# The order of the work within each turn of a transformer block that runs attention and MLP interleaved

**Trace summary.** The page is one execution under the profiler, slowest core; times in us unless marked ns, Lnnn a source line. Parts: engine busy times, 40 slices in busy tenths (PEclk is TensorE's granted clock), DMA queues, the critical chain, the costliest instruction groups (busy, mean ns, idle before and its releaser), DMA issues. The chain is left out here.

```text
span 974.1 us, 21998 instructions
## 1 busy us (share of the span) xinstructions
PE 799.3 (82%) x8545; PEld 697.2 (72%) x8545; DVE 521.3 (54%) x1095; ACT 413.0 (42%) x819; POOL 522.9 (54%) x1168
## 2 busy tenths in 40 slices
PE   5807996877769888987998898889979877969998
PEld 1407995666659777887987787778869767968565
DVE  4891646444744475557357545735753463553444
ACT  0424675434336535552554364356436524222220
POOL 1424564574782748575666758575677637800000
PEclk9955998978969988988899798989979997979998
DMA  6652002210230105112311411141131203111412
GB/s 201 210 128 25 1 0 64 20 13 8 15 60 7 11 8 111 9 11 46 75 10 9 107 9 14 20 98 10 12 58 13 14 3 60 10 25 28 155 67 87
DMA packets 54739, 44.64 MB, mean 46 GB/s; under 512 B 24264, under 2 KB 52556, under 8 KB 54578
## 3 DMA queue, kind: packets, MB, share of 16 engines
q1 hardware_dynamic: 52530, 40.96, 22.9%
q10 hardware_dynamic: 2112, 2.36, 0.7%
HBM read 27.70 MB, written 9.32 MB: 38 GB/s over the span
## 5 line engine op out<-in xcount | busy, mean ns | idle before, releaser
L778 PE MATMUL ring_ps<-hm_parts,w_hi 128*128 128x256 f32 x576 | 129.7, 316 | 36.9 <-DVE hm_rest L898 24.4
L778 PEld LDWEIGHTS ring_ps<-hm_parts,w_hi 128*128 128x128 f32 x576 | 102.8, 219 | 40.7 <-DVE hm_rest L898 25.8
L1241 DVE TENSOR_TENSOR g_lo<-g,g_hi 128x512 fp32r<-128x512 f32 (+1 forms) x80 | 51.6, 660 | 141.8 <-ACT g_hi L1146 141.5
L778 PE MATMUL ring_ps<-ha_parts,wqk_hi 128*128 128x512 f32 x256 | 90.9, 439 | 5.0 <-DVE ha_rest L898 4.6
L1400 PE MATMUL ring_ps<-w_hi,g_hi 128*128 128x288 f32 x288 | 86.4, 300 | 0.4 <-DVE g_lo L1241 0.4
L1402 PE MATMUL ring_ps<-w_hi,g_lo 128*128 128x288 f32 x288 | 85.4, 296 | 0.0
L1401 PE MATMUL ring_ps<-w_lo,g_hi 128*128 128x288 f32 x288 | 85.4, 296 | 0.0
L833 POOL TENSOR_TENSOR ln_rstd<-ln_var_eps,minus_half 128x4 f32<-128x4 f32 x16 | 16.3, 1018 | 124.7 <-DVE ln_var_eps L829 124.5
L1109 ACT ACTIVATE prob<-prob 128x1024 f32<-128x1024 f32 x32 | 33.9, 1060 | 74.1 <-DVE prob L1192 74.0
L854 PE MATMUL ring_ps<-ident,ln_xn 128*128 128x128 f32 (+1 forms) x192 | 39.3, 384 | 31.7 <-DVE ln_xn L842 26.4
L778 PE MATMUL ring_ps<-hm_parts,w_lo 128*128 128x256 f32 x288 | 64.0, 307 | 0.0
(11 more groups left out here) (235 smaller groups left out, 2214.2 us busy)
## 6 DMA issues: line engine op xcount, KB each, us to landing
gate<-gates SPq DMA_DIRECT2D x32, 288.0 KB, 5.8
pivot_rows<-elim SPq DMA_DIRECT2D x64, 64.0 KB, 3.7
x<-in_x_dram ACTq DMA_DIRECT2D x4, 576.0 KB, 6.8
mid<-x SPq DMA_DIRECT2D x4, 576.0 KB, 7.7
x<-in_x_dram SPq DMA_DIRECT2D x4, 576.0 KB, 4.0
x_back<-mid SPq DMA_DIRECT2D x4, 576.0 KB, 7.0
out_dram<-x SPq DMA_DIRECT2D x4, 576.0 KB, 3.0
out_dram<-x_back SPq DMA_DIRECT2D x4, 576.0 KB, 3.0
```

What stands on the lines that cost most here:

```text
L778: mm = pe.matmul(out, held, streamed, start=(i == 0), stop=(i == len(terms) - 1))
L1241: dve.tensor_tensor(lo, g32[:, j % 2, 0:len(fs) * HT], hi.bitcast(F32), ALU.subtract).then_inc(g_lo_done, 1)
```

**Old kernel.**

| | before |
|---|---|
| median of three runs | 980.94 us (980.61 to 980.98) |
| the profiled execution, its time | 976.0 us |
| its span | 974.1 us |
| mean granted TensorE clock | 0.887 of full speed |
| busy: TensorE products | 799.3 us (82%) |
| busy: VectorE | 521.3 us (54%) |
| busy: ScalarE | 413.0 us (42%) |
| busy: GpSimd | 522.9 us (54%) |

**Computes.**

```python
def _L0_cond_ref(x, c, W_qkv, b_qkv, W_proj, b_proj, W_fc1, b_fc1, W_fc2, b_fc2, W_ada, b_ada):
    ada = jax.nn.silu(c) @ W_ada + b_ada
    shift_msa, scale_msa, gate_msa, shift_mlp, scale_mlp, gate_mlp = jnp.split(ada, 6, axis=-1)
    h = _modulate(_layernorm(x), shift_msa, scale_msa)      # h * (1 + scale) + shift
    x = x + gate_msa * _attention(h, W_qkv, b_qkv, W_proj, b_proj)
    h = _modulate(_layernorm(x), shift_mlp, scale_mlp)
    mlp = jax.nn.gelu(h @ W_fc1 + b_fc1, approximate=True) @ W_fc2 + b_fc2
    return x + gate_mlp * mlp

def _L1_cond_ref(x, cond, P, W, b):
    U, _ = jnp.linalg.qr(P)
    R = _rotation(cond, W, b)                               # expm of a skew matrix, one for each sequence
    z = jnp.einsum('btn,nd->btd', x, U)
    z_rot = jnp.einsum('btd,bde->bte', z, R)
    return x + jnp.einsum('btd,nd->btn', z_rot - z, U)
```

**Change tried.** In every slot the same instructions are issued in another order, and `ring_jobs` and the loops of all four engines follow it. The transposes of the attention output move ahead of the first MLP chunk in turn 0. q is projected ahead of the probability transposes and k behind them. The residual of the projection moves ahead of VectorE's part of the third chunk in turn 0, with the statistics of the MLP's LayerNorm right behind it; its normalize moves into turn 1, its transposes to the end of turn 1, ahead of the third chunk, and its high and low parts to an earlier place in turn 2. GpSimd's program stays as it is.

```diff
--- before.py
+++ after.py
@@ -951,17 +951,17 @@
         return [("fc2", mg, 2 * half + p) for p, fs in steps if fs[0] == 0]
 
     for g, t in SLOTS:
+        if t == 0 and 1 <= g <= GROUPS:
+            jobs += [("ot", g - 1, k) for k in range(3)]
         jobs += chunk(g, t, 0)
+        if t == 1 and g + 1 < GROUPS:
+            jobs += [("ln", (ATTENTION, g + 1), k) for k in range(3)]
+        if turn_after(g, t, 2):
+            jobs += [("q",) + turn_after(g, t, 2)]
         if g < GROUPS:
             jobs += [("pt", g, t, i) for i in range(2)]
-        if t == 0 and 1 <= g <= GROUPS:
-            jobs += [("ot", g - 1, k) for k in range(3)]
-        if t == 1 and g + 1 < GROUPS:
-            jobs += [("ln", (ATTENTION, g + 1), k) for k in range(3)]
-        if t == 2 and 1 <= g <= GROUPS:
-            jobs += [("ln", (MLP, g - 1), k) for k in range(3)]
         if turn_after(g, t, 2):
-            jobs += [("q",) + turn_after(g, t, 2), ("k",) + turn_after(g, t, 2)]
+            jobs += [("k",) + turn_after(g, t, 2)]
         if g < GROUPS:
             jobs += [("o", g, t, w) for w in range(2)]
         jobs += chunk(g, t, 1)
@@ -969,6 +969,8 @@
             jobs += [("proj", g - 1, p) for p in range(GP)]
         if t == 3 and g + 1 < GROUPS:
             jobs += [("v", g + 1, p) for p in range(GP)]
+        if t == 1 and 1 <= g <= GROUPS:
+            jobs += [("ln", (MLP, g - 1), k) for k in range(3)]
         jobs += chunk(g, t, 2)
     return jobs
 
@@ -1087,9 +1089,12 @@
                 ring.wait_full(act, job)
                 act.copy(tile[:, t % 2, :], ring.bank(job)[:]).then_inc(ring.free_of(job), 1)
 
-            def take_qk(at):
+            def take_q(at):
                 if at:
                     take(("q",) + at, q_t, at[1])
+
+            def take_k(at):
+                if at:
                     take(("k",) + at, k_t, at[1])
 
             def take_v(g, p):
@@ -1147,23 +1152,26 @@
                                    ).then_inc(ring.free_of(job), 1)
 
             norm.high(act, (ATTENTION, 0))
-            take_qk((0, 0))
+            take_q((0, 0))
+            take_k((0, 0))
             act.wait_ge(v_begun, 1)
             for p in range(GP):
                 take_v(0, p)
             exponential((0, 0))
-            take_qk((0, 1))
+            take_q((0, 1))
+            take_k((0, 1))
             act.wait_ge(st.rotation_kept, 32)
 
             for g, t in SLOTS:
+                if t == 0 and 1 <= g <= GROUPS:
+                    o_high(g - 1)
                 gelu(g, t, 0)
+                if t == 2 and 1 <= g <= GROUPS:
+                    norm.high(act, (MLP, g - 1))
+                take_q(turn_after(g, t, 2))
                 if g < GROUPS:
                     take_prob_t(g, t)
-                take_qk(turn_after(g, t, 2))
-                if t == 0 and 1 <= g <= GROUPS:
-                    o_high(g - 1)
-                if t == 2 and 1 <= g <= GROUPS:
-                    norm.high(act, (MLP, g - 1))
+                take_k(turn_after(g, t, 2))
                 gelu(g, t, 1)
                 if t == 1 and g + 1 < GROUPS:
                     norm.high(act, (ATTENTION, g + 1))
@@ -1257,35 +1265,35 @@
             softmax_max((0, 0))
 
             for g, t in SLOTS:
+                if t == 0 and 1 <= g <= GROUPS:
+                    o_low(g - 1)
                 low(g, t, 0)
                 residual2(g, t, 0)
                 if t == 0 and g + 1 < GROUPS:
                     norm.normalize(dve, (ATTENTION, g + 1))
-                if t == 0 and 1 <= g <= GROUPS:
-                    o_low(g - 1)
                 if t == 1 and g + 1 < GROUPS:
                     norm.scale_up(dve, (ATTENTION, g + 1))
                     norm.shift_by(dve, (ATTENTION, g + 1))
                 if t == 2 and 1 <= g <= GROUPS:
                     norm.scale_up(dve, (MLP, g - 1))
                     norm.shift_by(dve, (MLP, g - 1))
+                    norm.low(dve, (MLP, g - 1))
                 if g < GROUPS:
                     take_o(g, t)
+                if t == 1 and 1 <= g <= GROUPS:
+                    norm.normalize(dve, (MLP, g - 1))
                 if t == 1 and g + 1 < GROUPS:
                     norm.low(dve, (ATTENTION, g + 1))
-                if t == 2 and 1 <= g <= GROUPS:
-                    norm.low(dve, (MLP, g - 1))
                 low(g, t, 1)
                 residual2(g, t, 1)
                 softmax_max(turn_after(g, t, 1))
-                low(g, t, 2)
-                residual2(g, t, 2)
                 if t == 0 and 1 <= g <= GROUPS:
                     for p in range(GP):
                         residual(("proj", g - 1, p), gate, gate_in, added)
-                if t == 1 and 1 <= g <= GROUPS:
+                    dve.wait_ge(added, g * GP)
                     norm.statistics(dve, (MLP, g - 1))
-                    norm.normalize(dve, (MLP, g - 1))
+                low(g, t, 2)
+                residual2(g, t, 2)
                 if t == 3 and g + 2 < GROUPS:
                     if g + 2 >= XR:
                         dve.wait_ge(x_in, 16 * (g + 2 - XR + 1))
@@ -1293,15 +1301,14 @@
 
         @block.tensor
         def _(pe):
-            def project_qk(at):
+            def project_qk(name, at):
                 if not at:
                     return
-                for n, name in enumerate("qk"):
-                    job = (name,) + at
-                    ring.wait_free(pe, job)
-                    c = (n * T + at[1]) * P
-                    product(pe, ring.bank(job)[:], ha, slice(0, TG), (st.wqk_hi, st.wqk_lo, st.wqk_r),
-                            slice(c, c + P), True).then_inc(ring.full_of(job), 1)
+                job = (name,) + at
+                ring.wait_free(pe, job)
+                c = ("qk".index(name) * T + at[1]) * P
+                product(pe, ring.bank(job)[:], ha, slice(0, TG), (st.wqk_hi, st.wqk_lo, st.wqk_r),
+                        slice(c, c + P), True).then_inc(ring.full_of(job), 1)
 
             def project_v(g, pairs):
                 for p in pairs:
@@ -1416,26 +1423,27 @@
             norm.transposes(pe, (ATTENTION, 0))
             pe.wait_ge(ones_set, 3)
             norm.wait_acts(pe, (ATTENTION, 0))
-            project_qk((0, 0))
+            project_qk("q", (0, 0))
+            project_qk("k", (0, 0))
             score((0, 0), 0)
             project_v(0, range(2))
             score((0, 0), 1)
             project_v(0, range(2, GP))
-            project_qk((0, 1))
+            project_qk("q", (0, 1))
+            project_qk("k", (0, 1))
 
             for g, t in SLOTS:
+                if t == 0 and 1 <= g <= GROUPS:
+                    transpose_o(g - 1)
                 chunk(g, t, 0)
+                if t == 1 and g + 1 < GROUPS:
+                    norm.transposes(pe, (ATTENTION, g + 1))
+                if t == 2 and g + 1 < GROUPS:
+                    norm.wait_acts(pe, (ATTENTION, g + 1))
+                project_qk("q", turn_after(g, t, 2))
                 if g < GROUPS:
                     transpose_prob(g, t)
-                if t == 0 and 1 <= g <= GROUPS:
-                    transpose_o(g - 1)
-                if t == 1 and g + 1 < GROUPS:
-                    norm.transposes(pe, (ATTENTION, g + 1))
-                if t == 2 and 1 <= g <= GROUPS:
-                    norm.transposes(pe, (MLP, g - 1))
-                if t == 2 and g + 1 < GROUPS:
-                    norm.wait_acts(pe, (ATTENTION, g + 1))
-                project_qk(turn_after(g, t, 2))
+                project_qk("k", turn_after(g, t, 2))
                 if g < GROUPS:
                     weigh_v(g, t)
                 score(turn_after(g, t, 1), 0)
@@ -1445,6 +1453,8 @@
                     project(g - 1)
                 if t == 3 and g + 1 < GROUPS:
                     project_v(g + 1, range(GP))
+                if t == 1 and 1 <= g <= GROUPS:
+                    norm.transposes(pe, (MLP, g - 1))
                 chunk(g, t, 2)
```

**Forecast.** TensorE, busy 82% of the span, was taken to bound the layers stage, with only its idle time to gain. Gains of 17 us (five middle groups), 12 (last two) and 5 (first two) sum to about 34: 947 us, range 925 to 965.

**Effect.** New time over old: 0.9691, so faster.

| | before | after |
|---|---|---|
| median | 980.96 us (980.61 to 984.58) | 948.98 us (947.72 to 960.26) |
| ratio to before | | 0.9691, 95% interval 0.9614 to 0.9769 |
| span of the profiled execution | 974.1 us | 945.8 us |
| mean granted TensorE clock | 0.887 | 0.898 |
| busy: TensorE products | 799.3 us (82%) | 786.6 us (83%) |

The kernel became 32 us faster. Both profiled executions run the same 8545 products, so the 12.7 us less of busy time are products that ran at a higher clock, not fewer ones.

What follows compares the result with a forecast made beforehand.

Steps and rivals of the forecast that it cites:

- the five groups with both norms: Middle groups: 3.3 + 3.0 + 2.1 + 1.6 us removed, 3.6 + 2.9 added, net about 3 to 4 each, 17 us together.
- the residual priced at its wait: TensorE's wait for the banks of the projection's residual, 12.9 us in all, counted as removed at 1.6 us per group.
- GpSimd holds the root: MLP root waits for GpSimd's four elimination steps; TensorE waits some 3.6 us anew in each of five groups.
- ScalarE's high parts hold the transposed probabilities: Turn 2: high parts before q and the probabilities give TensorE a new wait of 2.9 us per group, 20 in all.
- The move of the MLP's LayerNorm: Earlier statistics and normalize remove 3.3 + 3.0 us of TensorE waits per middle group, and add 3.6 + 2.9 us.
- Output transposes first: Turn 0: TensorE's wait for the output transposes' banks, 14.6 us in all, counted as removed at 2.1 us per group.
- q ahead of the probabilities: First two groups: fewer TensorE waits for the probabilities, about 5 us gained.
- The last groups: Last two groups, where GpSimd has no second root: about 12 us gained.
- The way to the other side: VectorE held in turn 1 ahead of the softmax, its chain some 5 us late per group: 990 us; slower given 0.04.

**Why the prediction was right in its sum and wrong in its parts.**

The forecast was 947 us (925 to 965), and the changed kernel took 948.98 us against 980.96. The sum was right, and in part by luck, as its terms were off in both directions. By place it forecast 5 us in the first groups, 17 us in the five groups with both norms and 12 us in the last; the traces show 11.0, 10.3 and 6.5 us.

The stretches of four kernels, from one profiled execution each, in us (first, where attention runs alone; second, where the first group's MLP sets in; four middle groups; last groups and the rotation):

| | first | second | middle | last |
|---|---|---|---|---|
| before | 64.96 | 77.37 | 350.40 | 308.52 |
| residual alone moved | 64.71 | 77.58 | 330.85 | 300.61 |
| the whole change | 53.94 | 76.06 | 341.43 | 301.99 |
| the whole change, one elimination step moved too | 53.80 | 68.58 | 320.78 | 299.53 |

**The main cause.** One part is enough for the whole gain: VectorE adds the projection's residual ahead of its work for the third MLP chunk in turn 0, instead of behind it. With that part alone the kernel took 950.69 us against 979.45 (ratio 0.969, 0.961 to 0.977), as much as the whole change. Before, the residual waited behind the low part of that chunk, the low part waited for ScalarE's GELU (VectorE idle for 3.87 us), and TensorE's next fc1 products stood 1.95 us for a ring bank that the residual had still to read. The whole change without this part was not run, so what the rest would give by itself is not shown.

**The step that failed: the residual priced at its wait.** The prediction booked 12.9 us for this bank wait, 1.6 us per group, and counted idle microseconds only. Moved alone, this part gave 28.8 us. In the traces, idle time fell by 15.4 us and the busy time of TensorE by 12.1 us, for the same work. A wait of TensorE here can cost its own length and then a stretch at the lower of its two clock levels (1.2 instead of 2.4 GHz): behind the bank wait, twelve transposes of a LayerNorm took 2.15 to 2.79 us in five groups, and 1.47 us in all five once the wait was gone, with a granted clock of 0.55 and of 1.00 in the group looked at. The Trainium skill, TensorE: Matmul & The Clock Gate, Part 1, puts it as "the default state is throttled, and activity releases the throttle". The trace agrees: in the changed kernel the clock was 1.00 ahead of a wait of 3.70 us and 0.50 in the twelve transposes behind it, which took 2.82 us.

**The other parts cancel.** After the residual these are left: output transposes first, q and the transposes of the attention's LayerNorm ahead of the probability transposes, the LayerNorm of the MLP moved forward. Together they make 950.69 into 948.98 us. They gain 10.8 us in the first stretch and lose 10.6 us in the middle groups. So the whole change holds its gain in other places than the residual alone does. Why they cost time in the middle groups is in part what the prediction had right:

- *GpSimd holds the root.* It said that the four elimination steps between two LayerNorm roots take 35.4 us, so that earlier statistics wait, and TensorE gets a new wait of 3.6 us. After the change the variance was ready at 411.25 us, the root started at 420.82 behind the fourth step, and TensorE waited 3.70 us; over the groups this wait was 2.0 to 3.7 us, except for 9.3 us in the first one, which the prediction did not have. With one step moved behind that root, and nothing else, the kernel took 918.86 us, 30 us less than the changed kernel. That limit is thus worth nearly as much as the whole gain.
- *ScalarE's high parts hold the transposed probabilities* in turn 2. It said 2.9 us per group, 20 us in all; 1.6 to 2.7 us was measured, 14.7 us in all. With the high parts put behind k, TensorE's waits for transposed probabilities fell from 27.4 to 9.4 us in sum, but 12.4 us came back as a wait for the low parts, and the kernel took 945.87 us, within the scatter.
- *The move of the MLP's LayerNorm is worth about nothing.* The prediction's terms, 3.3 + 3.0 us off and 3.6 + 2.9 us on per group, cancelled on paper. With this move undone the kernel took 952.03 us against 948.98.

**Output transposes first: a wait taken for another.** The prediction booked the 14.6 us of bank waits as removed. They are, but TensorE now waits 17.0 us for ScalarE, which repeats the last columns of the attention output at the very end of turn 3. As idle time the term should have been about zero: added to the residual alone, this part left TensorE's idle time in the middle groups at 34.3 us (34.1 without it). The time went from 950.69 to 944.86 us, within the scatter of both.

**q ahead of the probabilities: right place, wrong size, and given back.** The prediction gave it 5 us, in the first groups. Of the 22.4 us of waits for the probabilities before the change, 13.3 us lay in the stretch where attention runs with no MLP chunks, and only 2.7 us are left there. That stretch fell from 64.96 to 53.94 us, 11.0 us: 7.6 of them by q, and about 3 by the transposes of the attention's LayerNorm, which the change also put ahead of the probability transposes. But with q alone put back behind them the kernel took 943.25 us, so it was not slower. In the middle groups the waits for the probabilities were only 1.9 us before the change, and there the kernel with q put back is 12.5 us shorter, 10.5 of them busy time at a clock of 0.96 instead of 0.93. Its idle time is in shorter pieces: the waits of 2.2 to 2.7 us for the transposed probabilities fall to about 1 us and less. That this is why the clock is higher is likely but not shown.

**The last groups.** Forecast 12 us, found 6.5 us behind the last attention root, all of it idle time: TensorE's busy time there is 264.89 us before and 265.29 us after. The residual moved alone gave 7.9 us there, so the other parts, which the forecast counted on, are not seen to add anything.

**The way to the other side**, a softmax held back until TensorE waits for the probabilities again, did not come: that wait is 3.6 us in sum. VectorE was held (26.5 us for the roots in all), and TensorE paid for it at the transposes of the MLP's LayerNorm (26.4 us in all), not at the softmax.

**What to carry to other kernels.**

Price a TensorE wait by what it does to the products behind it too: compare the busy time of equal products between two kernels, or look at one row's duration after a wait. Before moving a producer earlier, ask each engine in its chain whether it is free by then, as a small operation (1 us of GpSimd here) can sit behind 35 us of unrelated work in a fixed order. Try the parts of a reordering singly: here one part alone gave as much as all of them, and the kernel with all of them went clearly below that only when the next limit was moved too (918.86 us). Compare stretches as well as totals: two kernels within 2 us of each other held their gain in different places.

**What the runs showed of the hardware.**

The granted clock amplified small differences in waits. With the residual moved alone, 8.6 us less idle time in the middle groups came with 11.0 us less busy time for the same 3724 products. How a wait acts on the clock is not a fixed price: after equal waits of 3.08 to 3.09 us the same twelve transposes took 1.53, 2.82, 1.53 and 1.73 us in four successive groups of one execution. Short waits can be followed by the lower level too: in the changed kernel the clock was 1.00 ahead of a wait of 2.24 us and 0.50 behind it. The Trainium skill (TensorE: Matmul & The Clock Gate, Part 1) says of the window in which the gate watches the array that it is free-running, and of the warm-up that it is run-variable. The four numbers, after equal waits, fit that; no run here shows where the window stood.
